# The transpose of the down-projection weights moved from the load of each tile to its store in DRAM scratch

**Trace summary.** The page is one execution under the profiler, slowest core; times in us unless marked ns, Lnnn a source line. Parts: engine busy times, 40 slices in busy tenths (PEclk is TensorE's granted clock), DMA queues, the critical chain, the costliest instruction groups (busy, mean ns, idle before and its releaser), DMA issues.

```text
span 9696.9 us, 82836 instructions; the slowest of 8 cores (9581.6 to 9696.9 us)
## 1 busy us (share of the span) xinstructions
PE 8059.6 (83%) x35862; PEld 3543.9 (37%) x35862; DVE 1484.7 (15%) x1417; ACT 665.5 (7%) x976; POOL 365.8 (4%) x292
## 2 busy tenths in 40 slices
PE   1676629999999999999999999577767767777777
PEld 1222204444444444444444444233323323333333
DVE  3355401111111111111111111000000000000000
ACT  0343200000000000000000000000000000000000
POOL 0003540000000000000000000000000000000000
PEclk9988759999999999999999999788888888888888
DMA  1233353333333333333333333455665666566555
GB/s 14 70 117 123 116 192 141 148 135 150 143 141 148 135 144 150 136 149 139 142 149 133 150 143 141 133 123 127 134 160 128 130 142 139 119 133 138 124 129 125
DMA packets 1635647, 1292.41 MB, mean 133 GB/s; under 512 B 1433493, under 2 KB 1494166, under 8 KB 1591190
## 3 DMA queue, kind: packets, MB, share of 16 engines
q1 hardware_dynamic: 219606, 925.35, 27.6%
q10 hardware_dynamic: 1411072, 360.72, 17.1%
q0 software_dynamic: 4608, 1.05, 0.2%
HBM read 1068.88 MB, written 219.20 MB: 133 GB/s over the span
## 4 chain that ended last, share of the span: by engine, by line
PE 68%; DMA 24%; POOL 3%; DVE 2%; issue 1%; another core or an unknown queue 1%; ACT 0%; SPq 0%; POOLq 0%; DVEq 0%; ACTq 0%
PE psG L998 25%; PE psU L1002 25%; DMA wdb<-dwbf 19%; PE psD L1137 14%; PE psC L701 4%; DMA hpan<-hscr 1%; DMA hb<-kpad 1%; DMA x1scr<-x_pan 1%; POOL xl L797 1%; POOL tf L795 1%; POOL tf L841 0%; POOL xl L843 0%; SPq L907 0%; DVE ulnb L652 0%
## 5 line engine op out<-in xcount | busy, mean ns | idle before, releaser
L998 PE MATMUL psG<-xfull,wgb 128*128 128x512 bf16 x11008 | 3275.3, 379 | 230.6 <-DVE wub L952 230.6
L1137 PE MATMUL psD<-hpan,wdb 128*128 128x512 bf16 x11008 | 2579.6, 399 | 954.4 <-DMA wdb<-dwbf 829.9
L1002 PE MATMUL psU<-xfull,wub 128*128 128x512 bf16 x11008 | 3275.2, 379 | 0.0
L1137 PEld LDWEIGHTS psD<-hpan,wdb 128*128 128x128 bf16 x11008 | 1113.6, 102 | 2420.3 <-issue 1254.6
L998 PEld LDWEIGHTS psG<-xfull,wgb 128*128 128x128 bf16 x11008 | 1077.2, 98 | 1531.5 <-issue 233.7
L1002 PEld LDWEIGHTS psU<-xfull,wub 128*128 128x128 bf16 x11008 | 1077.4, 98 | 1299.8 <-issue 1.7
L1157 DVE SCALAR_TENSOR_TENSOR ot<-psD,dsb,x1t 128x512 f32<-128x512 f32 x128 | 96.1, 751 | 3437.0 <-PE psD L1137 3109.8
L701 PE MATMUL psC<-ulnb,Mtiles 128*128 128x512 bf16 x2112 | 491.1, 388 | 86.6 <-DVE x_pan L664 60.2
L1033 DVE SCALAR_TENSOR_TENSOR hb<-psU,usb,sgs 128x512 bf16<-128x512 f32 x344 | 257.6, 749 | 1686.4 <-ACT sgs L1019 1668.5
L1019 ACT ACTIVATE sgs<-psG,gsb 128x512 f32<-128x512 f32 x344 | 217.8, 684 | 2158.4 <-PE psG L998 2106.7
L938 DVE CAST wgb<-wi 128x4096 bf16<-128x4096 int32 x86 | 197.3, 2294 | 976.0 <-DMA wi<-gwl 976.0
(11 more groups left out here) (146 smaller groups left out, 978.1 us busy)
## 6 DMA issues: line engine op xcount, KB each, us to landing
wdb<-dwbf ACTq DMA_DIRECT2D x128, 2752.0 KB, 31.3
wi<-gwl SPq DMA_DIRECT2D x86, 2048.0 KB, 9.0
wi<-uwl SPq DMA_DIRECT2D x86, 2048.0 KB, 7.9
wi<-dwT SPq DMA_DIRECT2D x86, 2048.0 KB, 7.9
dwbf<-dwc SPq DMA_DIRECT2D x86, 1024.0 KB, 3.9
hscr<-hb SPq DMA_DIRECT2D x86, 512.0 KB, 2.8
hpan<-hscr SPq DMA_DIRECT2D x8, 5504.0 KB, 56.9
x1scr<-x_pan SPq DMA_DIRECT2D x4, 8192.0 KB, 24.4
```

The source lines that it names most:

```text
L998: mmg[c] = t.matmul(psG[c][:, :], wgb[ft % 2][:, 128 * k:128 * k + 128], xfull[:, R * k + PAN * c:R * k + PAN * c + PAN], start=(k == 0), ...
L1002: mmu = t.matmul(psU[c][:, :], wub[ft % 2][:, 128 * k:128 * k + 128], xfull[:, R * k + PAN * c:R * k + PAN * c + PAN], start=(k == 0), sto ...
L1137: mm = t.matmul(psD[dm % 2][:, :], wdb[dm % 2][:, 128 * ftt:128 * ftt + 128], buf[:, PAN * fl:PAN * (fl + 1)], start=(ftt == 0), stop=(ftt ...
```

**Timings so far.**

| quantity | before |
|---|---|
| timed runs, median of 5 | 10303.53 us (9983.07 to 10936.64) |
| profiled execution, time | 9698.88 us |
| profiled execution, span of the slowest core | 9696.9 us |
| TensorE matmul busy | 8059.6 us (83%) |
| VectorE / ScalarE busy | 1484.7 us / 665.5 us |
| DMA moved, mean | 1292.41 MB, 133 GB/s |
| DMA packets, and those under 512 B | 1635647, 1433493 |
| granted TensorE clock, by core | 0.926 to 0.933 |

**Reference program.**

```python
def ffn(x, gate_w, gate_s, up_w, up_s, down_w, down_s):   # weights are int32
    gate = x @ (gate_w.astype(f32) * gate_s).T             # gate_w: 11008 x 4096
    up   = x @ (up_w.astype(f32) * up_s).T
    h    = silu(gate) * up
    return h @ (down_w.astype(f32) * down_s).T             # down_w: 4096 x 11008

x = x + s4_conv(layernorm(x))      # a long convolution, as Toeplitz matmuls
x = x + ffn(layernorm(x))
```

**Change tried.** The scratch is renamed and gets the order output tile, partition, feature block, column. Stage B's store writes each row of a cast block as 32 pieces of 128 bf16 (256 B), one per output tile, and is issued from ScalarE's DMA queue instead of SyncE's. Stage C's load of a weight tile reads one contiguous row of 11008 bf16 (22016 B) per partition. The values that reach each tile are the same as before.

```diff
-    dwbf = nc.dram_tensor("dwbf", [DFF, D], BF16, kind=scr_kind).ap()
+    dwbt = nc.dram_tensor("dwbt", [NT, 128, NFT, 128], BF16, kind=scr_kind).ap()
...
-                def _(y, ft=ftc):
-                    W(y, "Y", ("sV", m_castd[ftc]))
-                    dst_d = AP(dwbf.tensor, 128 * ftc * D, [[D, 128], [1, D]])
-                    m_dwst[ftc] = I(y.dma_start(dst_d, dwc[ftc % 2][:]), f"sDw{ftc % 2}", 16)
-                Y(_)
+                def _(sc, ft=ftc):
+                    W(sc, "A", ("sV", m_castd[ftc]))
+                    dst_d = AP(dwbt.tensor, ftc * 128,
+                               [[NFT * 128, 128], [128 * NFT * 128, NT], [1, 128]])
+                    src_d = AP(dwc[ftc % 2], 0, [[D, 128], [128, NT], [1, 128]])
+                    m_dwst[ftc] = I(sc.dma_start(dst_d, src_d), f"sDw{ftc % 2}", 16)
+                A(_)
...
             def wd_src(gi):
                 dm = gi % NT
-                return AP(dwbf.tensor, 128 * dm, [[D, 128], [128 * D, NFT], [1, 128]])
+                return AP(dwbt.tensor, dm * 128 * NFT * 128, [[NFT * 128, 128], [1, NFT * 128]])
```

**Effect.** Run time went down by 10.6%.

| quantity | before | after |
|---|---|---|
| timed runs, median | 10151.97 us (9702.21 to 10936.64, 10 runs) | 8912.36 us (8684.09 to 9850.9, 6 runs) |
| ratio of undisturbed runs, after / before | | 0.8945, 95% interval 0.8866 to 0.9024 |
| span of core 6 in the profile | 9696.9 us | 8678.5 us |

The kernel became 10.5% faster.

A forecast was written before the change was run, and what follows sets the result against it. The weight-tile load was taken to bound the down-projection. Gains of 830 (tile waits), 205 (clock) and 20 (panel changes), about 1050 us, take the profiled run from 9699 to about 8650; timed runs lie higher: 9000 us, range 8600 to 9450.

The forecast's parts named there:

- the price of a piece: Down-projection weight-tile load: each 256 B piece costs 2.8 ns, from 31.3 us over 11008 pieces.
- The estimate of the new load: Down-projection: the weight tile's 2752 KB in long rows land in about 10.6 us, hidden behind 18.6 us of matmuls.
- The clock term: Down-projection: without gaps that cost clock, the matmuls run in 2375 us instead of 2580, 205 us less.
- The waits: Down-projection: all 829.9 us of weight-tile waits go; of 103.4 us at three panel changes, 20 us go.
- The store counted for nothing: Gate/up stage: a store of 4096 pieces takes 12 us instead of 3.9, in a 55 us period; no cost counted.
- The rival to slower: Gate/up stage: store takes 70 us, periods stretch from 55 to 70 us, about 10540 us; chance of slower 0.03.

**Why the prediction was right, and where its reason was wrong.**

The time was 8912.36 us in the median, and the ratio to the time before is 0.8945 (0.8866 to 0.9024). The forecast of 9000 us with 8600 to 9450 holds, and so does its sum: about 1050 us were forecast, 1018.4 us were measured on one core's span (9696.9 to 8678.5 us). That the median lies within 1% of 9000 is in part luck, since the six timed runs reach from 8684.09 to 9850.9 us; the sum is the better test.

**The main cause.** The down-projection was bound by the load of its weight tiles, 31.3 us for 18.6 us of matmuls. The new layout lets the load land in 10.6 us, and TensorE's waits for it fall from 829.9 us to nothing. What made the old load slow was its addresses: rows of 8192 B in DRAM, so that a tile's pieces lay 8 KB apart between partitions and 1 MB apart within one. This is shown by one run: with 256 B of padding per row as the only edit to the kernel before (8448 B and 1056 KB), the unchanged 11008 pieces of 256 B landed in 17.7 us, and the cores ended at 8737.8 to 8753.6 us against 9581.6 to 9696.9. That edit alone brings over nine tenths of the gain: on one core 9696.9 - 8739.1 = 957.8 of 1018.4 us.

**The step that failed: the price of a piece.** The prediction read 31.3 us / 11008 = 2.8 ns as what a piece of 256 B costs, and so took the number of pieces for the cause. Padded, a piece costs 17.7 us / 11008 = 1.6 ns. With the 11008 pieces close together but not touching (512 B between partitions, 64 KB within one) the load landed in 18.2 us. The same price, used on the store's 4096 pieces, gave 12 us where 6.2 were measured. The time came out right all the same, and as far as the reason goes that is luck: long rows remove the bad pitch and the small pieces at once, and the sum needed only the 31.3 and the 10.6 us. A clue was in the profile before: from 7000 to 8000 us the DMA engines were 0.63 busy, although TensorE waited for a weight tile 102 times in 128 tiles. Neither the engines nor TensorE was full. The clue alone doesn't tell addresses from a queue that hands out its pieces too slowly; the padded run does, with the same pieces from the same queue.

The Trainium skill bears on this. Its page "DMA: Bandwidth & Descriptors", section "Latency and other measured facts", gives for copies between HBM tensors 207 GB/s at a row pitch of 512 KiB, 164 at 2 MiB and 103 at 4 and 8 MiB; a padding of 4 KiB brings the 4 MiB pitch back to full rate, and one of 192 B does not. The runs here agree in kind and differ in size: pitches of 8 KB and 1 MB together were enough to hurt loads of small pieces, and 256 B per row cured it. The page's reason, that the streams of the partitions meet in the same memory channels, is an inference there, and no run here shows the channels.

**What the small pieces did cost.** They cost DMA engine time, most of which hides behind the matmuls. Padded, the engines are 0.96 busy in the stretch 7000 to 8000 us; with rows of 22016 B they are 0.53 busy for slightly more data (187 against 183 GB/s). At 17.7 us a load just fits under the 18.6 us of a tile; at 10.6 us it has room. On one core the changed kernel ends 60.6 us ahead of the padded one (8678.5 against 8739.1 us). The waits account for about 56 of them: at the start of the down-projection the padded kernel waits 76.7 us for weight tiles, the changed one 55.5 us for half-panels; later it waits another 24.2 us for weight tiles, the changed one not at all; and at the panel changes it waits 80.1 us against 69.4.

**The estimate of the new load** (10.6 us, scaled from the int32 load's 7.9 us for 2048 KB) was met: 10.6 us.

**The clock term** was 205 us and came out as 193.5 us (2579.6 to 2386.1 us of TensorE time). The 11 us that were not won lie, where this was looked at, behind TensorE's stops: in the 3.6 us after the wait at a panel change the granted clock was 0.50 and only 9 matmuls ran, and over the rest of that panel a matmul took 586.6 us / 2709 = 216.5 ns, not 215.7, which is 2.3 us lost behind one stop.

**The waits** were sized a little wrong, in directions that nearly cancel. All of the 829.9 us for the weight tile were taken off. They held one wait of 80.4 us at the start of the down-projection, and there 55.5 us stay as waits for the first half-panels. The three panel changes fell by 34 us (103.4 to 69.4), where 20 were taken off, and 20.9 us of waits for VectorE's output step, which were not counted, went too. In all TensorE's idle time fell by 829.5 us where 850 were forecast. What stays at a panel change is a half-panel's load that is issued only when the panel ends: at one change it landed 31.9 us later, where TensorE needs it after 9.3 us.

**The store counted for nothing**, as forecast. With the old store and only the load changed, the down-projection had the same rows (2388.5 us busy, 122.1 idle, against 2386.1 and 124.9), and the gate/up stage ran 6488 matmuls in 1400 us with the new store, 6489 with the old. The SiLUs did start later, as the prediction allowed: from 3000 to 5900 us the first pair of a block came 18.3 us before the second in the median, where it had come 26.3 us before it, so about 8 us later, and TensorE lost nothing by it.

**The rival to slower**, a small-piece store of 70 us that stretches the 55 us periods, did not come: the store lands in 6.2 us.

What stays open: whether the 8 KB between partitions or the 1 MB within one does the harm, since the padding moved both. With 512 B pieces, partitions that touch and 2 MB within a partition, the load landed in 15.2 us, so the large step alone is not enough, at least where pieces merge (that load went out in packets of 2 KB). A power of two alone isn't enough either: pitches of 512 B and 64 KB are powers of two as well, and there the load landed in 18.2 us. No run padded one of the two pitches alone.

**What to carry to other kernels.**

When a strided load is slow, look at the DMA engines' busy share before blaming the number of pieces: where a load is waited for while the engines are partly idle (0.63 busy here), its time divided by its pieces need not be the price of a piece. A pitch that is a large power of two, here 8 KB together with 1 MB, is then worth a test. Padding the rows of a scratch tensor by 256 B is a change of a few lines, and here it brought over nine tenths of the gain. Where the layout is free, put the transpose on the side that has slack and let the side that is waited for read long rows: that removes the pitch and the engine time together.

**What the runs showed of the hardware that was not expected.**

- Where pieces of neighbouring partitions touch in DRAM, the load went out in larger packets, four pieces in each: about 2760 packets a load in place of 11008 (256 B pieces), and about 1400 in place of 5504 (512 B pieces). With a gap of 256 B between them it was again about 11020.
- The unpadded load, split over two queues, landed sooner, but not in half the time: halves of 5504 pieces landed in 23.0 and 19.6 us on one core, against 31.3 us for the whole on one queue, and the cores ended at 9160.8 to 9489.8 us.
- Stores of 1 MB in 4096 pieces of 256 B landed in 6.2 us, 1.6 times the 3.9 us of 8 KB rows. The prediction's 2.8 ns a piece would have made it 12 us.
